# Transposes of the gated hidden rows read as float32r instead of float32, in a cross-attention and mixture-of-experts kernel

## The chip, the cores and the metric

The kernel runs on 1 core of one Trainium2 chip. The metric is the device time of one execution in microseconds (us); lower is better. TensorE multiplies, VectorE, ScalarE and GpSimd work on tiles, SyncE and GpSimd issue the transfers.
## What is computed

The reference adds a two-layer graph attention to x (4 graphs of 512 rows, 512 columns) and then an expert layer. What matters here is the second part:

```python
def _swiglu(h):
    g, u = jnp.split(h, 2, axis=-1)
    return jax.nn.silu(g) * u
...
xt = x.reshape(-1, H)                       # 2048 rows, H = 512
cw = _combine_weights(xt, gate_w)           # 4 of 16 experts for each row
for e in range(E):
    a = _swiglu(xt @ expert_up_w[e].T)      # I = 352 columns after the gate
    out = out + cw[:, e:e + 1] * (a @ expert_down_w[e].T)
out = out + _swiglu(xt @ shared_up_w.T) @ shared_down_w.T
```

The kernel normalizes x ahead of this, and adds the result to x.

## The kernel before

The engines run separate programs, written out by hand, that meet at semaphores. The order of work on each engine is the order of its code.

**Attention, 0 to about 484 us.** Eight units (graph, layer) of 32 tiles. VectorE makes scores (`slope_step`, `score_step`), GpSimd subtracts the maximum (`from_max`), TensorE transposes (`transpose_step`), ScalarE takes the exponential, TensorE mixes (`mix_step`). Each head needs a row broadcast over the partitions in `t_sb`; SyncE writes rows to memory and reads them back (`rows_out`, `row_in`), two heads ahead. At unit 2, head 5, the same queue also writes zeros to the 128 padding rows of `xn_rows` and `out` from `zrow` (L435 to L437), in pieces of a quarter of a row. At the very start VectorE reduces the attention vectors into `wa` and then signals `wa_ready` (L956), for which TensorE's and SyncE's first work waits.

**Experts, from about 484 us.** Each step is one tile of 128 rows with one set of weights. There are 32 shared steps (16 tiles, two halves of the shared expert) and then the routed slots, whose expert is read from a table. Weights and inputs are split into a high and a low float32r part, and each product is three: high by high, high by low, low by high. For one step s:

- `up` (L1588 to L1590): 24 products of 352 columns, from `xT_hi`, `xT_lo` and the weights in `split`.
- ScalarE takes silu of the first half (`sg`). In the shared part GpSimd multiplies it by the second (L585), in the routed part VectorE does (L1314). The result is `hid`, 128 rows by 352.
- `turn_hidden` (L1613): three transposes bring `hid` into bank 0 of `f_ps`, with 128, 128 and 96 columns of it as the weights and the identity `ident` as the moving operand.
- ScalarE makes `hidT_hi` of it (L853, L854, or L866, L867), VectorE (L1322) or GpSimd (L589) `hidT_lo`.
- `down` (L1603 to L1605): nine products of 512 columns. VectorE weighs the rows (L1332), and GpSimd scatters them to `out` with an accumulating transfer (L631).

TensorE's order in the routed part is down of slot r, `turn_hidden` of slot r + 1, up of slot r + 2, four transposes of the next inputs (L1575). So the gated rows of a slot are turned right between a down and an up. Where a slot's expert is a new one, ScalarE and VectorE also split a further expert's weights in three pieces (L841, L1308), between their work for the slot.

## Time and profile before

| | us |
|---|---|
| median of 3 runs | 1237.05 |
| lowest and highest | 1235.32, 1238.05 |
| the profiled execution, its own time | 1236.98 |
| its span, first to last instruction | 1235.3 |

| engine | busy, us | share of the span |
|---|---|---|
| TensorE products | 1182.8 | 96% |
| TensorE weight loads | 1086.5 | 88% |
| VectorE | 800.9 | 65% |
| ScalarE | 578.3 | 47% |
| GpSimd | 663.2 | 54% |

The chain that ended last lies on TensorE for 75% of the span and on VectorE for 11%. PE stands for TensorE's products, PEld for its weight loads, which run beside the products; DVE is VectorE, ACT ScalarE, POOL GpSimd, SPq SyncE's queue of transfers. L1613 is line 1613 of the kernel. A record of a product runs to the end of its results, so that consecutive records overlap; the chain of waits shows how long each held the path. The profile writes float32 for both formats of a TensorE operand.

### The profile page before, as it was taken

Reading aid. Unit: us, or ns where it says so; the run is one execution under the profiler, and the core shown is the slowest. Engines: PE = TensorE matmul, PEld = TensorE weight load, DVE = VectorE, ACT = ScalarE, POOL = GpSimd, SP = SyncE. Lnnn points to the kernel's source line nnn. Section 1 sums busy time; section 2 is a strip of 40 time slices with the busy share of each in tenths; the row PEclk is TensorE's granted clock in tenths of the full one; section 3 lists DMA queues with packets and bytes.
Section 4 is the critical chain, followed back from the end, with each engine's and each line's share of the span. In section 5 each row is a group of like instructions: output and inputs, shape, how many; then the busy total and the mean of one; then the engine's idle time right before and its main releaser. Section 6 shows DMA issues by size and latency. Waiting matters only on the chain.

```text
span 1235.3 us, 26120 instructions
## 1 busy us (share of the span) xinstructions
PE 1182.8 (96%) x7801; PEld 1086.5 (88%) x7802; DVE 800.9 (65%) x1688; ACT 578.3 (47%) x1310; POOL 663.2 (54%) x793
## 2 busy tenths in 40 slices
PE   4989999999999998999999989999999999999996
PEld 1978999898999998999998889999999999999896
DVE  5889799987988778308979254443555545454642
ACT  2567677576757677334333343322333333342431
POOL 3776567555555656245544645454555555555552
PEclk9989999998999989899999999999999999999998
DMA  6311121311221241611111264554665656665543
GB/s 199 107 38 44 35 63 53 97 51 36 70 74 39 67 182 44 213 18 21 24 18 18 48 200 96 140 146 79 147 150 140 157 140 157 146 151 145 144 77 59
DMA packets 50685, 118.35 MB, mean 96 GB/s; under 512 B 10800, under 2 KB 11824, under 8 KB 50608
## 3 DMA queue, kind: packets, MB, share of 16 engines
q0 software_dynamic: 18832, 43.26, 19.1%
q1 hardware_dynamic: 31776, 74.10, 17.8%
q8 instruction: 43, 0.70, 0.2%
q14 instruction: 34, 0.28, 0.1%
HBM read 85.23 MB, written 32.11 MB: 95 GB/s over the span
## 4 chain that ended last, share of the span: by engine, by line
PE 75%; DVE 11%; issue 5%; POOL 2%; ACT 2%; DMA 2%; DVEq 1%; ACTq 0%; SPq 0%; POOLq 0%
PE o_ps L1407 13%; PE o_ps L1588 8%; PE o_ps L1589 8%; PE o_ps L1590 8%; PE tr_ps L1392 7%; PE f_ps L1603 5%; PE f_ps L1605 5%; PE f_ps L1604 5%; DVE attention L1009 3%; PE f_ps L1613 2%; PE tr_ps L1575 2%; PE tr_ps L1588 1%; PE tr_ps L1589 1%; PE tr_ps L1590 1%; DMA out_rows<-t_sb,sidx 1%
## 5 line engine op out<-in xcount | busy, mean ns | idle before, releaser
L483 POOL TENSOR_SCALAR attention<-attention,mx 128x512 f32<-128x512 f32 x256 | 189.1, 742 | 170.1 <-DVE mx L1009 168.0
L1588 PE MATMUL o_ps<-split,xT_hi 128*128 (+1 forms) x720 | 241.8, 336 | 3.8 <-DVE xT_lo L1318 3.1
L1589 PE MATMUL o_ps<-split,xT_hi 128*128 (+1 forms) x720 | 233.8, 325 | 0.0
L1590 PE MATMUL o_ps<-split,xT_lo 128*128 (+1 forms) x720 | 232.6, 323 | 0.0
L631 POOL DMA_INDIRECT out_rows<-t_sb,sidx x72 | 121.1, 1682 | 168.7 <-DVE t_sb L1332 101.7
L694 ACT ACTIVATE attention<-tr_ps 128x512 f32<-128x512 f32 x256 | 153.1, 601 | 121.6 <-PE tr_ps L1392 119.9
L998 DVE SCALAR_TENSOR_TENSOR f_ps<-f_ps,scol,t_sb 128x512 f32<-128x512 f32 x256 | 180.7, 752 | 11.7 <-ACT f_ps L687 7.1
L1392 PE MATMUL tr_ps<-ident,attention 128*128 128x128 f32 x1024 | 163.4, 284 | 11.5 <-POOL attention L483 10.7
L1314 DVE TENSOR_TENSOR hid<-sg,o_ps 128x352 f32<-128x352 f32 x73 | 38.0, 520 | 188.1 <-ACT sg L845 187.7
L1407 PEld LDWEIGHTS o_ps<-feat_even,attention 128*128 128x128 f32 x1024 | 135.3, 203 | 11.5 <-issue 9.7
L1588 PEld LDWEIGHTS o_ps<-split,xT_hi 128*128 128x128 f32 x720 | 135.9, 189 | 7.7 <-issue 6.8
L1392 PEld LDWEIGHTS tr_ps<-ident,attention 128*128 128x128 f32 x1024 | 127.0, 160 | 15.3 <-POOL attention L483 13.8
L1407 PE MATMUL o_ps<-feat_even,attention 128*128 128x65 f32 x1024 | 137.4, 280 | 0.0
L1407 PEld LDWEIGHTS o_ps<-attention 128*128 128x128 f32 x1024 | 131.9, 196 | 5.2
L1589 PEld LDWEIGHTS o_ps<-split,xT_hi 128*128 128x128 f32 x720 | 136.2, 189 | 0.0
L1590 PEld LDWEIGHTS o_ps<-split,xT_lo 128*128 128x128 f32 x720 | 136.1, 189 | 0.0
L1603 PE MATMUL f_ps<-split,hidT_hi 128*128 (+3 forms) x312 | 130.3, 418 | 3.8 <-POOL hidT_lo L590 3.8
L1407 PE MATMUL o_ps<-attention 128*128 128x65 f32 x1024 | 131.9, 273 | 0.0
L845 ACT ACTIVATE sg<-o_ps 128x352 f32<-128x352 f32 x73 | 34.0, 466 | 207.8 <-PE o_ps L1590 207.8
L1009 DVE CUSTOM_DVE_ANT_0 attention<-f_ps,attention 128x512 f32<-128x512 f32 x192 | 128.9, 681 | 3.4 <-POOL attention L529 3.1
L1605 PE MATMUL f_ps<-split,hidT_lo 128*128 (+3 forms) x312 | 123.8, 397 | 0.0
L1604 PE MATMUL f_ps<-split,hidT_hi 128*128 (+3 forms) x312 | 122.9, 394 | 0.0
(251 smaller groups left out, 2204.6 us busy)
## 6 DMA issues: line engine op xcount, KB each, us to landing
w_stage<-in_experts SPq DMA_DIRECT2D x36, 704.0 KB, 5.6
t_sb<-t_rows SPq DMA_DIRECT2D x64, 256.0 KB, 3.2
w_stage<-in_experts SPq DMA_DIRECT2D x18, 768.0 KB, 6.6
x_sb<-in_x SPq DMA_DIRECT2D x4, 1024.0 KB, 7.0
out_rows<-x_sb SPq DMA_DIRECT2D x4, 1024.0 KB, 5.8
xn_rows<-x_sb SPq DMA_DIRECT2D x4, 1024.0 KB, 4.7
out_rows<-t_sb POOLq DMA_DIRECT2D x16, 256.0 KB, 4.0
out_rows<-t_sb,sidx POOLq DMA_INDIRECT x72, 4.8
```

Of the source, the lines that this page charges most:

```text
L483: nc.gpsimd.tensor_scalar(ring[:, r % RING, :], ring[:, r % RING, :], -1.0, mx[:, r % RING:r % RING + 1], ALU.mult, ALU.add).then_inc(shif ...
L694: nc.scalar.activation(eT[:, r % RING_T, :, :], tr_ps[:, r % 2, :, :], ACT.Exp).then_inc(exp_ready, 1)
L998: nc.vector.scalar_tensor_tensor(z_ps[:, r % 2, :], t_ps, scol[:, u % 2, c, h:h + 1], t_sb[:, q % 2, :], ALU.add, ALU.min).then_inc(z_read ...
L1009: nc.vector.tensor_tensor_reduce(out=ring[:, slot, :], in0=z_ps[:, r % 2, :], in1=masks[UNITS[u][0]][:, c, :], scale=1.0, scalar=3.0e38, o ...
L1392: last = nc.tensor.transpose(tr_ps[:, r % 2, m, :], ring[:, r % RING, m * P:(m + 1) * P], ident[:])
L1407: last = nc.tensor.matmul(mix_ps(q)[:, c, :], eT[:, r % RING_T, m, :], feats[u % 2][:, m, h, :], start=(m == 0), stop=(m == NC - 1))
L1588: nc.tensor.matmul(bank, xT_hi[:, i, k, :], hi, start=(k == 0), stop=False)
L1589: nc.tensor.matmul(bank, xT_hi[:, i, k, :], lo, start=False, stop=False)
L1590: last = nc.tensor.matmul(bank, xT_lo[:, i, k, :], hi, start=False, stop=(k == KC - 1))
L1603: nc.tensor.matmul(f_ps[:, 2, :], hidT_hi[0:rows, c, :], hi, start=(first and c == 0), stop=False)
L1604: nc.tensor.matmul(f_ps[:, 2, :], hidT_hi[0:rows, c, :], lo, start=False, stop=False)
L1605: last = nc.tensor.matmul(f_ps[:, 2, :], hidT_lo[0:rows, c, :], hi, start=False, stop=(final and c == DC - 1))
```

## The change

The transposes of `turn_hidden` get operands of type float32r: `hid_r`, another name for the memory of `hid`, and `ident_r`, a float32r copy of the identity that VectorE makes before it signals `wa_ready`. The result in `f_ps` is written through a float32r view and read as float32, as before. `hid` is still written as float32. Since `ident_r` takes 512 bytes of each partition, `zrow` is halved from 128 to 64 columns and the padding rows are written in sixteen pieces.

```diff
@@ -137,6 +137,7 @@
+        ident_r = sb("ident_r", [P, P], f32r)
@@ -208,7 +209,9 @@
-        hid = sb("hid", [P, I])
+        with nc.sbuf_tensor("hid", [P, I], f32) as hid:
+            pass
+        hid_r = sb("hid_r", [P, I], f32r)
@@ -216,7 +219,7 @@
-        zrow = sb("zrow", [PADS, D // 4])
+        zrow = sb("zrow", [PADS, D // 8])
@@ -433,8 +436,8 @@
-                            for a in range(0, D, D // 4):
-                                sp.dma_start(rows[T:T + PADS, a:a + D // 4], zrow[:]).then_inc(pads_out, 16)
+                            for a in range(0, D, D // 8):
+                                sp.dma_start(rows[T:T + PADS, a:a + D // 8], zrow[:]).then_inc(pads_out, 16)
@@ -636,7 +639,7 @@
-                    pool.wait_ge(pads_out, 128)
+                    pool.wait_ge(pads_out, 256)
@@ -953,6 +956,8 @@
+            dve.wait_ge(consts, 1)
+            then(nc.vector.tensor_copy(ident_r[:], ident[:]))
             dve.sem_inc(wa_ready, 1)
@@ -1610,7 +1615,7 @@
-                    last = nc.tensor.transpose(f_ps[0:rows, 0, c * P:(c + 1) * P], hid[:, c * P:c * P + rows], ident[:])
+                    last = nc.tensor.transpose(f_ps[0:rows, 0, c * P:(c + 1) * P].bitcast(f32r), hid_r[:, c * P:c * P + rows], ident_r[:])
```

On SyncE, at unit 2, head 5 of the attention, this stood before. `t_sb` is the broadcast of one head's row, `t_rows` the rows of the next unit:

```order
L391 DMA t_sb<-t_rows 128x512 x7
L433 DMA gate_sb<-in_gateT 128x4x16
L437 DMA xn_rows<-zrow 128x128 x4
L437 DMA out_rows<-zrow 128x128 x4
L391 DMA t_sb<-t_rows 128x512
L383 DMA t_rows<-st_sb 8x512
L391 DMA t_sb<-t_rows 128x512 x3
```

And this stands there after the change:

```order
L394 DMA t_sb<-t_rows 128x512 x7
L436 DMA gate_sb<-in_gateT 128x4x16
L440 DMA xn_rows<-zrow 128x64 x8
L440 DMA out_rows<-zrow 128x64 x8
L394 DMA t_sb<-t_rows 128x512
L386 DMA t_rows<-st_sb 8x512
L394 DMA t_sb<-t_rows 128x512 x3
```

The queue has eight writes more ahead of the next broadcast and of the next unit's rows; nothing else of it has moved.

On VectorE, at the start of the program, before:

```order
L953 TENSOR_TENSOR prod<-w_sb,att_bc 128x512 [waits w0_in]
L954 TENSOR_REDUCE wa<-prod 128x8 [waits setup_dve]
L953 TENSOR_TENSOR prod<-w_sb,att_bc 128x512 [waits setup_dve]
L954 TENSOR_REDUCE wa<-prod 128x8 [waits setup_dve]
L960 BN_STATS stats<-x_sb 128x6 [waits setup_dve,x_in0]
L960 BN_STATS stats<-x_sb 128x6 [waits x_in0] x3
```

and after:

```order
L956 TENSOR_TENSOR prod<-w_sb,att_bc 128x512 [waits w0_in]
L957 TENSOR_REDUCE wa<-prod 128x8 [waits setup_dve]
L956 TENSOR_TENSOR prod<-w_sb,att_bc 128x512 [waits setup_dve]
L957 TENSOR_REDUCE wa<-prod 128x8 [waits setup_dve]
L960 CAST ident_r<-ident 128x128 [waits consts,setup_dve]
L965 BN_STATS stats<-x_sb 128x6 [waits setup_dve,x_in0]
L965 BN_STATS stats<-x_sb 128x6 [waits x_in0] x3
```

The cast stands between the second reduction and the statistics, ahead of the signal `wa_ready`. On TensorE no instruction has moved; the three transposes only have other operands.

## Rows read from the trace of the kernel before

**Rows 1.** Chain of waits, whole span: shares by line.

```profile
by line: PE o_ps L1407 13.2%; PE o_ps L1588 8.0%; PE o_ps L1589 7.7%; PE o_ps L1590 7.6%; PE tr_ps L1392 6.9%; issue 5.4%; PE f_ps L1603 5.0%; PE f_ps L1605 5.0%; PE f_ps L1604 4.9%; DVE attention L1009 2.9%; PE f_ps L1613 2.3%; PE tr_ps L1
```

**Rows 2.** Stretches: length, PE busy (records), granted clock, DMA share, GB/s.

```profile
484.00:712.00 228.00, 221.33 (x1297) 0.98 0.23 54
712.00:1235.30 523.30, 506.14 (x2961) 0.99 0.56 134
```

**Rows 3.** One slot at 896 us: chain (start, us), then timeline of PE, PEld.

```profile
896.38 0.33 PE f_ps L1613 x3
896.71 0.17 PE o_ps L1588
...
896.22 0.49 PE L1613 MATMUL f_ps<-ident,hid 128*128 128x128 f32 x3
896.44 0.19 PEld L1588 LDWEIGHTS o_ps<-split,xT_hi 128*128 128x128 f32 x1
896.55 0.19 PEld L1589 LDWEIGHTS o_ps<-split,xT_hi 128*128 128x128 f32 x1
```

**Rows 4.** Records of line L1613: count, ns min/median/max, first and last start.

```profile
L1613 PEld LDWEIGHTS f_ps<-ident,hid x315: 123/138/228, 505.6 to 1220.8; 128*128 128x128 f32 x105, 128*96 128x96 f32 x53
L1613 PE MATMUL f_ps<-ident,hid x315: 270/272/421, 505.7 to 1220.9; 128*128 128x128 f32 x105, 128*96 128x128 f32 x53
```

**Rows 5.** Records of a float32 line (L1463) and of two float32r lines.

```profile
L1463 PE MATMUL f_ps<-w_sb,ctx_sb x32: 592/595/1220, 14.2 to 305.6; 128*128 128x512 f32 x32
L1566 PE MATMUL f_ps<-entry,row_hot x64: 277/281/387, 622.5 to 676.4; 128*128 128x256 f32 x64
L1566 PEld LDWEIGHTS f_ps<-entry,row_hot x64: 186/188/192, 622.3 to 676.3; 128*128 128x128 f32 x64
L1603 PE MATMUL f_ps<-split,hidT_hi x312: 387/397/632, 509.9 to 1220.0; 128*128 x72, 96*128 x36, 128*128 128x512 f32 x32, 96*128 96x512 f32 x16
```

**Rows 6.** Weight loads before 16-column products: float32 transposes (L1452), ordinary float32 (L1476).

```profile
172.96 0.32 PEld L1452 LDWEIGHTS f_ps<-ident,st_sb 16*128 16x128 f32 x4 [0.17 <-issue]
523.30 0.97 PEld L1476 LDWEIGHTS f_ps<-gate_sb,x_sb 128*128 128x128 f32 x8
L1476 PEld LDWEIGHTS f_ps<-gate_sb,x_sb x128: 186/192/337, 273.5 to 546.5; 128*128 128x128 f32 x128
```

**Rows 7.** Chain in a slot with a new expert, and TensorE's wait there.

```profile
766.46 0.34 PE f_ps L1613 x3
...
772.68 0.48 DVE hid L1314
...
773.97 0.42 PE o_ps L1588
...
PE o_ps L1588 <- DVE xT_lo L1318: 3.1, 15, 0.2
```

**Rows 8.** Chain at 645 to 654.5 us, the entry tables: shares by line.

```profile
by line: DVE entry L1262 25.7%; DVE slot_hot L1259 17.1%; DVE row_hot L1255 13.7%; PE f_ps L1566 12.9%; DVE entry L1261 10.3%; DVE entry L1263 9.0%; issue 5.9%; PE f_ps L1603 2.4%; PE f_ps L1604 2.4%; PE tr_ps L1589 1.7%; PE tr_ps L1590 1.7
```

**Rows 9.** Timeline of VectorE and TensorE at the start; the cast of tri.

```profile
9.91 0.69 DVE L954 TENSOR_REDUCE wa<-prod 128x8 f32<-128x512 f32 x1
10.75 1.01 PE L1439 MATMUL f_ps<-ctx_sb,wa 128*16 128x512 f32 x1 [10.75 <-DVEq L956]
11.09 0.69 DVE L960 BATCH_NORM_STATS2 stats<-x_sb 128x6 f32<-128x512 f32 x1 [0.50 <-DMA x_sb<-in_x]
L1206 DVE CAST tri_r<-tri x1: 228/228/228, 587.0 to 587.0; 128x128 fp32r<-128x128 f32 x1
```

**Rows 10.** SyncE's issues at 168 to 173 us; landing of L391; ScalarE's read.

```profile
168.66 1.98 SPq L437 DMA_DIRECT2D xn_rows<-zrow  x4
...
172.96 0.33 SPq L391 DMA_DIRECT2D t_sb<-t_rows  x1
DMA to landing us min/median/max: 3.0/3.2/5.6
180.10 0.60 ACT L687 ACTIVATE f_ps<-t_sb 128x512 f32<-128x512 f32 x1
```

## The prediction

> **What bounds the kernel now.** I read the chain of waits first, since it says which engine's work sets the end. The line that the change rewrites, the transposes of the gated rows (L1613), holds 2.3% of the chain over the whole span [rows 1]; 2.3% of 1235.3 us is 28.4 us. The stretch table comes next. From 484 us on, TensorE is busy 221.3 of 228.0 us and 506.1 of 523.3 us, at a granted clock of 0.98 and 0.99 of full speed, that is at the 2.4 GHz level [rows 2]. So time that leaves TensorE there leaves the kernel, as long as nothing else is late. Then one ordinary slot: the last down product ends at 896.38, the three transposes hold the chain for 0.33 us, and the first up product takes over at 896.71 [rows 3]. One group of three therefore costs 0.33 us, 110 ns a transpose. The line has 315 records, which is 105 groups [rows 4]. 28.4 us over 0.33 us says that 86 of them lie on the chain; 19 lie beside some other work that is later.
>
> **Transposes, step by step.** A transpose is a weight load of the rows and a product that moves the identity through. Which of the two sets the 110 ns? The load record lasts 138 ns and the product record 272 ns [rows 4], but both hold a fixed latency that overlaps the neighbours, so I take slopes.
>
> Products first. In plain float32 a product of 512 columns takes 595 ns and our 128 columns 272 ns: 323 ns over 384 columns, 0.84 ns a column. In the short format 512 columns take 397 ns and 256 columns 281 ns: 116 ns over 256, 0.45 ns a column [rows 4, 5]. Carried down to 128 columns the short format would read 281 - 58 = 223 ns, 49 ns under the 272. If the format alone sets the moving rate, a transpose occupies the array for 110 - 49 = 61 ns.
>
> Loads next, because a shorter product uncovers the load of the next one. The trace has two rates. Four transposes of 16 columns, whose products are too short to matter, have their loads in 0.32 us; with a last record of 138 ns, as in [rows 4], they are (0.32 - 0.138) / 3 = 61 ns apart. Eight ordinary float32 loads before 16-column products stand (0.97 - 0.192) / 7 = 111 ns apart [rows 6]. So a transposing load is 61 ns and an ordinary one 111 ns. The ordinary load lasts 192 ns in float32, and 188 ns in the short format [rows 5, 6]: the format doesn't change it, so I hold the 61 ns to belong to the transpose and to stay. I choose this as the likeliest reading, though no row shows a transpose in the short format.
>
> A load begins when the product before it begins. At the end of the group this matters: the first up product's load starts at 896.44, the next one at 896.55, 0.11 us later [rows 3]. Today that 111 ns is hidden behind the third transpose's own 110 ns. With a transpose of 61 ns it is not: the first up product starts 111 ns after the third transpose, whatever the format. The group becomes 61 + 61 + 111 = 233 ns where it was 330: **97 ns less**, not 147.
>
> Now where the groups lie. There are 15 slots in which a new expert's weights are split. There the chain leaves TensorE at the end of the third transpose (766.46 + 0.34), goes to ScalarE's copy and its split, then VectorE's splits, the gate product, the x split, and comes back at 773.97 [rows 7]; the wait at its end stands 15 times. In these the end of the third transpose counts, 3 x 49 = 147 ns earlier; the other group of such a slot is beside the chain. 15 x 0.147 = 2.2 us. The other 71 groups give 71 x 0.097 = 6.9 us. Between about 622 and 676 us VectorE's entry tables pace the loop: of the 9.5 us from 645 on, 76% of the chain is VectorE's [rows 8]. A faster TensorE makes the half of these seven groups that is on the chain wait there: 0.35 us lost. Transposes in all: **-8.8 us**.
>
> **The cast of the identity.** It is one 128x128 cast on VectorE, as the one of tri, 228 ns [rows 9]. It stands behind the second reduction (9.91 + 0.69 us) and ahead of the signal for which TensorE's first product waits, which starts at 10.75 [rows 9]. ScalarE, SyncE's round trip of the rows and the features all hang on that product, so I count it fully: +0.25 us with its own completion wait. The statistics queued behind it wait for x until 11.09 anyway. ident itself is filled by GpSimd in the first 2 us, so its wait costs nothing.
>
> **The zero rows.** The eight writes become sixteen of half the width. SyncE needs 1.98 us for four, 0.50 us each [rows 10]; eight more are 4.0 us on its queue. No row shows a 64-column write. If issue went by bytes alone, the eight more would add 0; if it is a fixed cost, 4.0 us. I take the fixed cost, since the broadcast of four times the bytes issues in 0.33 us [rows 10]. Queued behind them is a row broadcast into t_sb, at 172.96 now. It would go out at about 176.75 and land 3.2 us later, at 179.9; ScalarE reads it at 180.10 [rows 10]. So the 3.9 us of slack is just used up: 0 to 0.5 us, I take +0.15. The wait count of 256 is long reached when the gathers begin. Gating still writes plain float32 on the same engines, at no change.
>
> **The sum.** Profiled execution 1236.98 us (span 1235.3 and 1.7 around it, 0.07 under the median 1237.05): 1236.98 - 8.8 + 0.25 + 0.15 = **1228.6 us**.
>
> **A rule that speaks against it.** The 61 ns load rests on narrow transposes of 16 rows. The Trainium skill, page "TensorE: Matmul & The Clock Gate", section "LDWEIGHTS (loading the stationary operand)", gives a load as its columns over 1.2 GHz, which would be 107 ns for 128 columns of any kind. By it, the ordinary load's 111 ns agrees and the transposing load's 61 ns does not. By that rule the change would give the result of the first rival below.
>
> **Rivals.** (1) **Load bound.** The product gets short but the load turns into the ordinary one: transposes are 111 ns apart, the third load with its 96 columns 96/128 of that, 83 ns, and then the first up load 111 ns. 111 + 83 + 111 = 305 against 330, 25 ns x 86 = 2.1 us, 1235.3 us. For it: 188 ns loads are all that the short format has shown [rows 5]. Against: plain float32 has 192 ns too and drops to 138 ns in a transpose.
>
> (2) **Nothing changes.** A transpose moves 32-bit words through, and its product may take the same two steps a column whatever the type says: 272 ns stays. Then only the two small costs remain, 1237.4 us. For it: no row parts format from transpose in a product; the 0.84 ns slope fits both kinds of float32. The Trainium skill, page "TensorEngine Tiling (Array Packing)", section "Restrictions and Gotchas", lists one transpose mode for FP32 and FP32R input together; no run here shows it yet.
>
> (3) **The other side.** The new type loses the quick transpose and is run as an ordinary float32 product is: two records for each. 222 ns instead of 110, 336 ns more a group, 86 x 0.336 = 28.9 us, 1266 us. It decides as soon as the line has 630 records. Against: the short products have one record each.
>
> (4) **More than I take.** If the first up load were hidden after all, a group saves 147 ns: 86 x 0.147 = 12.6 us, 1224.8 us. Against: the load spacing in [rows 3].
>
> **Chances.** Forecast 0.48 (it covers 1226 to 1231.5, and a product that gains only a part, 1232 to 1234); load bound 0.15; nothing changes 0.28; slower 0.06; more 0.03. Of the load-bound case some falls beyond 0.2% (2.5 us, about what a measurement of this kernel can tell from no change). Faster: 0.48 + 0.03 + 0.06 = 0.57; same 0.09 + 0.28 = 0.37; slower 0.06. The range must reach the case of no change with its two costs and the spread of the runs: 1226 to 1238.4. The likeliest case's own range is 1226 to 1231.5.
>
> **What would show it.** Step by step: the product record of the transposes at about 223 ns (272: rival 2; 630 records: rival 3); their load at 138 ns (188: rival 1); 0.23 us a group on the chain; a first up product that starts 0.11 us after the third transpose; PE's wait for the hid rows and xT_lo in new-expert slots no longer than now plus 0.1 us; ident_r's cast near 10.6 us and TensorE's first product near 11.0; the t_sb broadcast at about 176.8 us. I am wrong if TensorE turns out to wait for the gather, the scatter or the splits by what it saved, or if the granted clock falls.

## The result and the profile after

| | before | after |
|---|---|---|
| median of 20 runs each, us | 1237.41 | 1234.34 |
| lowest and highest, us | 1232.92, 1243.24 | 1232.02, 1238.91 |
| profiled execution, us | 1236.98 | 1236.07 |
| its span, us | 1235.3 | 1234.4 |

The ratio after to before is 0.997, with a 95% interval of 0.9957 to 0.9983. Timed again in a later comparison the same kernel had 0.9959 (0.9942 to 0.9976). So the change makes the kernel faster, by 3 to 5 us. The forecast was 1228.6 us, 8.4 us less than the profiled execution of before; the time fell into the range, but the forecast gain came to less than half.

The records of the changed line (they answer to [rows 4]), and of the lines beside it in the timeline of one slot (they answer to [rows 3]; columns: start and length in us, engine, line, operation, count):

```profile
L1618 PEld LDWEIGHTS f_ps<-ident_r,hid_r x315: 123/138/228, 508.1 to 1218.6; 128*128 128x128 f32 x105, 128*96 128x96 f32 x53
L1618 PE MATMUL f_ps<-ident_r,hid_r x315: 222/228/282, 508.2 to 1218.7; 128*128 128x128 f32 x105, 128*96 128x128 f32 x53
```

```profile
895.75 0.36 PE L1618 MATMUL f_ps<-ident_r,hid_r 128*128 128x128 f32 x3
895.95 0.39 PE L1593 MATMUL o_ps<-split,xT_hi 128*128 x1
896.18 0.32 PE L1594 MATMUL o_ps<-split,xT_hi 128*128 x1
...
895.52 0.45 PEld L1618 LDWEIGHTS f_ps<-ident_r,hid_r 128*128 128x128 f32 x3
895.91 0.19 PEld L1593 LDWEIGHTS o_ps<-split,xT_hi 128*128 128x128 f32 x1
896.02 0.19 PEld L1594 LDWEIGHTS o_ps<-split,xT_hi 128*128 128x128 f32 x1
```

There are still 315 records, their product record went from 272 to 228 ns, their load record stayed at 138 ns. The three products now take 0.36 us to the end of the last instead of 0.49. The first up product (L1593) starts at 895.95 and the second only at 896.18, 0.23 us later. This gap is not new, as it was 241 ns before; what has grown is the one in front of it, from T3 to the first up product, from 27 to 71 ns. The starts of the single records, as medians of the 105 groups, say it in ns (the last column is a median of its own, not the sum of the others):

```
                 T1-T2  T2-T3  T3-up1  up1-up2  up2-up3   T1 to up3
before             113    108      27      241      161         651
after               63     63      71      235      161         593
96 columns first    63     64      85      234      160         604
```

T is a transpose, up an up product; the last row is a kernel of a later section. T1 to up3 is 58 ns shorter, and from the end of the last down product to the end of the first or the second up product it is 60 or 59 ns; the prediction had 97. The single loads of the slot above start at 895.519 (beside the last down product), 895.752, 895.841, then the up loads at 895.913 and 896.022. Each load starts when the one ahead of it has run: 89 ns after a load of 128 columns of `hid_r`, 72 ns after the one of 96, 109 ns after the ordinary one.

I also took the periods of the loop, from the first transpose of one group to the first of the next, medians in us:

| | number | before | after |
|---|---|---|---|
| shared steps, sum of 31 periods | 31 | 212.68 | 211.01 |
| last shared to first routed | 1 | 7.10 | 6.67 |
| ordinary routed slots | 43 | 6.720 | 6.667 |
| slots between ordinary and new | 13 | 6.920 | 6.919 |
| slots with a new expert | 16 | 7.256 | 7.252 |

The gain between these two traces is 1.7 us in the shared part, 0.4 at the seam and 43 x 0.053 = 2.3 in the ordinary slots, 4.4 us in all. Of the seam's 0.4 only 0.06 can be put down to the change: that one period is 6.73 us in the trace of the costs alone, with float32 transposes, and 7.46 and 7.54 us in two traces with float32r ones. So the change gives about 4.0 us. The medians of the other 29 slots gain nothing. The stretches (they answer to [rows 2]; length, PE busy, PEld, DVE, ACT, POOL, granted clock, DMA share, GB/s) show 4.8 us less TensorE work:

```profile
484.00:712.00 228.00, 220.70 (x1294) 206.11 (x1293) 135.24 (x282) 85.29 (x235) 108.02 (x129) 0.96 0.24 54
712.00:1234.00 522.00, 501.97 (x2965) 460.38 (x2963) 252.89 (x413) 178.43 (x348) 272.33 (x297) 0.99 0.58 134
```

506.14 + 221.33 = 727.47 before, 501.97 + 220.70 = 722.67 after. The chain of the whole span can't be set beside [rows 1]: it now runs through the scatter for a tenth of the span:

```profile
by line: PE o_ps L1412 12.6%; DMA out_rows<-t_sb,sidx 9.9%; issue 8.2%; PE tr_ps L1397 6.5%; PE o_ps L1593 5.9%; PE o_ps L1594 5.4%; PE o_ps L1595 5.4%; PE f_ps L1608 3.8%; PE f_ps L1610 3.8%; PE f_ps L1609 3.8%; DVE attention L1014 3.2%; P
```

There are two reasons. Around 900 us the releaser inferred for the weighing is a transfer that landed at nearly the same time as the product for which it really waited: the weighing at 896.15 starts 0.24 us after the end of the last down product, about as at the end of the kernel (0.26). From about 1034 us on the scatters are late in earnest, as the next paragraphs show.

**The end is late.** GpSimd issues the scatter of a slot when VectorE has weighed it, and only when the scatter before it has landed. Here are the last weighing and the last scatter before:

```profile
1221.09 0.75 DVE L1332 TENSOR_SCALAR t_sb<-f_ps,w_tab 128x512 f32<-128x512 f32 x1 [0.98 <-PE f_ps L1605]
1222.72 1.60 POOL L631 DMA_INDIRECT out_rows<-t_sb,sidx  x1 [2.73 <-DVE t_sb L1332]
```

and after:

```profile
1218.96 0.76 DVE L1337 TENSOR_SCALAR t_sb<-f_ps,w_tab 128x512 f32<-128x512 f32 x1 [0.99 <-PE f_ps L1610]
1221.82 1.60 POOL L634 DMA_INDIRECT out_rows<-t_sb,sidx  x1 [1.83 <-issue]
```

The weighing comes 2.13 us earlier, the scatter only 0.90 us. It is issued 2.86 us after the start of its weighing instead of 1.63, so 1.2 us of the gain are lost behind TensorE. The backlog begins at the 43rd routed slot, whose scatter, issued at 1022.07, landed 11.5 us later (8.8 us for the same slot before). In the 29 slots behind it the scatters are issued 2.9 to 9.5 us after their weighings, where 1.6 to 5.2 was usual before. The spread of all the landings of that line, before and after:

```profile
DMA to landing us min/median/max: 4.4/4.8/8.8
DMA to landing us min/median/max: 4.6/4.9/11.5
```

The same delay of the last scatter behind its weighing, in the other traces with groups of normal length:

| kernel | last scatter behind its weighing, us |
|---|---|
| costs alone (float32) | 1.63 |
| transposes alone | 3.65 |
| 96 columns first | 2.62 |
| after, again | 2.87 |
| inputs too, two traces | 4.48, 4.02 |
| scores too | 2.98 |
| scores filled | 1.64 |

Six of the seven other traces with float32r groups of this length end 1 to 3 us late in this way, and neither of the two with float32 groups, before and costs alone. That the shorter groups bring the backlog on is not shown, as the seventh, the filled one, hasn't got it.

**The stretch between attention and experts.** The first hidden transpose after comes 2.5 us later than before (508.2 against 505.7 us), though the last attention tile begins 0.3 us earlier. Between these two points the stretches 490 to 500 us read, before and then after:

```profile
490.00:500.00 10.00, 7.08 (x41) 6.97 (x41) 8.07 (x9) 5.67 (x7) 2.17 (x2) 0.69 0.47 139
490.00:500.00 10.00, 7.70 (x37) 7.70 (x38) 6.50 (x8) 5.80 (x7) 2.17 (x2) 0.53 0.48 143
```

The granted clock was 0.50 for 10.2 us before (from 493.9) and for 17.1 us after (from 490.5). That isn't the change's: the second trace of after has 10.2 us of it, and takes 24.7 us from the last attention tile to the first hidden transpose, as before did, where this one takes 27.4.

**The start.** The cast costs what was said, and hides behind something larger. VectorE's and TensorE's timeline after (they answer to [rows 9]; in brackets the idle time before and what ended it):

```profile
8.76 0.69 DVE L956 TENSOR_TENSOR prod<-w_sb,att_bc 128x512 f32<-128x512 f32 x1 [8.62 <-DMA att_bc<-in_an]
...
11.66 0.23 DVE L960 CAST ident_r<-ident 128x128 fp32r<-128x128 f32 x1
```

```profile
12.04 1.87 PE L1444 MATMUL f_ps<-ctx_sb,wa 128*16 128x512 f32 x2 [12.04 <-DVEq L961]
```

TensorE starts 1.29 us later than before (10.75). Of that 1.03 us are the transfer of `att_bc`, which landed that much later in this execution (VectorE's first product at 8.76 instead of 7.73), and 0.26 the cast. In four further traces TensorE's first product starts at 10.33, 11.22, 11.25 and 11.69 us, with the cast or without it: the landing decides. From VectorE's first product it is 3.02 us in the three traces without the cast at this place and 3.28 us in the three with it, so the 0.26 us are the cast's.

SyncE's queue at the zero rows (it answers to [rows 10]):

```profile
170.14 0.32 SPq L394 DMA_DIRECT2D t_sb<-t_rows  x1
170.50 0.44 SPq L436 DMA_DIRECT2D gate_sb<-in_gateT  x1
170.98 3.83 SPq L440 DMA_DIRECT2D xn_rows<-zrow  x8
174.85 4.72 SPq L440 DMA_DIRECT2D out_rows<-zrow  x8
179.61 0.43 SPq L394 DMA_DIRECT2D t_sb<-t_rows  x1
```

Eight writes take 3.83 and 4.72 us, 0.48 to 0.59 us each: the issue is a fixed cost, as taken. This execution runs 2.3 us late at that place, so the broadcast at 179.61 stands for about 177.3 on the clock of before, 0.5 us later than forecast. VectorE's slope work that reads it started 0.67 us late and had made that good one tile further on.

### The profile page after: what moved, and what is told of

Same layout as the page of the kernel before. It is cut to its first block, busy times and chain, and to the rows that moved or that the text cites. A ratio compares the mean times of both kernels' runs of the same rounds, so it can differ in the third digit from the quotient of the medians.

```text
span 1234.4 us, 26130 instructions
## 1 busy us (share of the span) xinstructions
PE 1176.3 (95%) x7801; PEld 1082.8 (88%) x7802; DVE 799.0 (65%) x1689; ACT 578.1 (47%) x1310; POOL 671.1 (54%) x793
## 4 chain that ended last, share of the span: by engine, by line
PE 62%; DVE 12%; DMA 10%; issue 8%; POOL 4%; DVEq 1%; ACT 1%; POOLq 0%; SPq 0%; ACTq 0%
PE o_ps L1412 13%; DMA out_rows<-t_sb,sidx 10%; PE tr_ps L1397 7%; PE o_ps L1593 6%; PE o_ps L1594 5%; PE o_ps L1595 5%; PE f_ps L1608 4%; PE f_ps L1610 4%; PE f_ps L1609 4%; DVE attention L1014 3%; PE tr_ps L1593 2%; PE tr_ps L1594 1%; DVE f_ps L1003 1%; PE tr_ps L1595 1%; PE tr_ps L1580 1%
## 5 line engine op out<-in xcount | busy, mean ns | idle before, releaser
L1593 PE MATMUL o_ps<-split,xT_hi 128*128 (+1 forms) x720 | 240.6, 334 | 5.6 <-DVE xT_lo L1323 4.5
L1003 DVE SCALAR_TENSOR_TENSOR f_ps<-f_ps,scol,t_sb 128x512 f32<-128x512 f32 x256 | 180.8, 752 | 10.2 <-ACT f_ps L690 5.5
L1397 PE MATMUL tr_ps<-ident,attention 128*128 128x128 f32 x1024 | 162.9, 284 | 12.0 <-POOL attention L486 11.3
L1593 PEld LDWEIGHTS o_ps<-split,xT_hi 128*128 128x128 f32 x720 | 136.0, 189 | 7.8 <-issue 6.9
```

The costliest lines, as they stand in the source:

```text
L1003: nc.vector.scalar_tensor_tensor(z_ps[:, r % 2, :], t_ps, scol[:, u % 2, c, h:h + 1], t_sb[:, q % 2, :], ALU.add, ALU.min).then_inc(z_read ...
L1397: last = nc.tensor.transpose(tr_ps[:, r % 2, m, :], ring[:, r % RING, m * P:(m + 1) * P], ident[:])
L1593: nc.tensor.matmul(bank, xT_hi[:, i, k, :], hi, start=(k == 0), stop=False)
```

## The experiments

Slot periods are those of the table above. Where "ratio" stands, it is to the kernel before in the same comparison. The labels of lines move by a few from kernel to kernel.

### The costs alone, and the transposes alone

The first kernel is after with the float32 transposes back; the cast and the sixteen writes stay.

```diff
-                    last = nc.tensor.transpose(f_ps[0:rows, 0, c * P:(c + 1) * P].bitcast(f32r), hid_r[:, c * P:c * P + rows], ident_r[:])
+                    last = nc.tensor.transpose(f_ps[0:rows, 0, c * P:(c + 1) * P], hid[:, c * P:c * P + rows], ident[:])
```

> The kernel after the change with the old operands put back in the three transposes (float32 hid and ident), while the cast of the identity at the start and the sixteen writes of zeros stay. It measures what these two cost by themselves. Theory A (the shortfall lies in the transposes: a group gave 61 ns instead of 97, and slots with a new expert gave nothing): the costs are as forecast, 0.4 us, so the time is that of before to within 1 us, ratio 1.000 to 1.001. Theory B (the shortfall lies in the costs: the start came 1.3 us later and the broadcast behind the zeros was late): ratio 1.0015 to 1.003, 2 to 4 us slower than before.

Measured: ratio 1.000 (0.9981 to 1.0018), 12 runs; periods 6.72, 6.919 and 7.255 us, as before. The costs are too small to see in the time, whose interval leaves room for 2.2 us at most, and the loop doesn't know of them.

The second is before with the float32r transposes (the same edit of `hid` and of the transpose as in the change, not shown again), the identity's copy put into the memory of `ctx_sb` late in the attention, so that `zrow` stays wide and nothing is cast at the start.

```diff
-        ctx_sb = sb("ctx_sb", [P, N])
+        with nc.sbuf_tensor("ctx_sb", [P, N], f32) as ctx_sb:
+            pass
+        ident_r = sb("ctx_r", [P, N], f32r)[:, 0:P]
...
+                if r == R * (NU - 1) + 9:
+                    dve.wait_ge(consts, 1)
+                    then(nc.vector.tensor_copy(ident_r, ident[:]))
```

> The kernel before with float32r transposes and neither cost: the float32r identity lies in the memory of the context tile, free by then, and is made by VectorE late in the attention part; the zeros keep their eight writes. Theory A: the gain is that of the groups alone, 31 x 0.07 + 43 x 0.053 + 0.5 = 4.9 us from the slot periods of the two profiles, ratio 0.9960 (0.9950 to 0.9975). Theory B, with the costs worth 2 to 4 us: ratio 0.9945 or less.

Measured: ratio 0.9972 (0.9951 to 0.9992); periods 6.667, 6.92 and 7.255 us, shared part 210.92 us. That is after without its costs, and it isn't faster than after. So the missing 5 us were not eaten by the cast or by the writes: the transposes themselves give less than forecast, and this kernel too ends late, with its last scatter 3.65 us behind the weighing.

### The group issued twice, in either format

Two kernels issue the three transposes twice, one on top of before, one on top of after, by the same edit.

```diff
-                for c in range(DC):
+                for c in (0, 1, 2, 0, 1, 2):
```

> The kernel before with each group of three transposes issued twice (the second writes the same values again). An ordinary routed slot has a period of 6.72 us now. Both theories: products of 110 ns pace float32 transposes, so three more are 0.33 us and the period becomes 7.05 us. In slots with a new expert (periods of 6.92 and 7.26 us): if VectorE's weigh and splits pace them, as theory A has it, the 7.26 stays below 7.35; if the end of the transposes does, it becomes 7.6.

> The kernel after with each group of three float32r transposes issued twice. It measures what another transpose costs in the short format when no other product hides its load. Theory A (the load of 128 rows that a transpose needs is 88 ns, 72 ns for 96 columns): 88 + 88 + 72 = 248 ns more, period 6.67 -> 6.92 us. The prediction's own figure (load and product 61 ns each): 183 ns more, 6.85 us. If the short format were no shorter: 330 ns, 7.00 us.

Measured, medians in us, in each cell once and then twice:

| | float32: before, twice | float32r: after, twice |
|---|---|---|
| ordinary slots | 6.720, 7.03 | 6.667, 6.896 |
| shared part, 31 periods | 212.68, 221.25 | 211.01, 217.25 |
| new-expert slots | 7.256, 7.133 | 7.252, 7.25 |
| whole kernel, one execution, twice | 1261.49 | 1250.7 |

Three more float32 transposes cost 0.31 us, 103 ns each; three more float32r ones 0.229 us, 76 ns each (0.201 us and 67 ns in the shared part). The forecast's 61 ns is under both, an ordinary load's 111 ns above both.

The row of new-expert slots is the test of the other step. A group that is 0.31 us longer does not lengthen them at all; they are even 0.12 us shorter, for a reason that stays open. So the end of the third transpose isn't what they wait for.

### Two ladders: what a transposing load takes

Thirty more transposes ahead of each group, in five sets of six, whose results are not used. In float32r, on after:

```diff
+                for k, m in ((P, P), (P, 64), (P, 32), (64, P), (16, P)):
+                    for n in range(6):
+                        nc.tensor.transpose(f_ps[0:m, 0, 0:k].bitcast(f32r), hid_r[0:k, 0:m], ident_r[0:k, 0:k])
```

> After plus thirty further float32r transposes ahead of each group, in five sets of six, written to the same bank and not used: 128 rows by 128 columns of hid_r, 128 by 64, 128 by 32, 64 by 128, 16 by 128 (rows by columns that are loaded; the identity that is moved has as many columns as there are rows). Read by the spacing of the loads within a set. Theory A, the transposing load paces the group and its time goes by what is loaded: 89 ns at 128 by 128 as in the changed kernel, and with the 72 ns seen there for 96 columns a slope of 0.53 ns a column, so 55 ns at 64 columns, and at 32 columns no less than the product's own 58 ns (0.45 ns a column times 128). Rival B, the spacing of 89 ns is not the load's but a fixed cost of each pair of load and product: about 89 ns in all five sets. Rival C, it is the moving side that sets it: 89 ns in the first three sets, less with 64 rows and 61 ns with 16 rows. If rows and columns both count, 64 rows by 128 columns stands between 61 and 89 ns and 16 rows by 128 columns at 61 ns.

In float32, on before, the same with `hid` and `ident`:

```diff
+                for k, m in ((P, P), (64, P), (32, P), (16, P), (64, 64)):
+                    for n in range(6):
+                        nc.tensor.transpose(f_ps[0:m, 0, 0:k], hid[0:k, 0:m], ident[0:k, 0:k])
```

> Before plus thirty further float32 transposes ahead of each group, in five sets of six, not used: 128 rows by 128 columns, 64 by 128, 32 by 128, 16 by 128, 64 by 64 (rows by columns loaded; rows is also the number of columns moved). The float32r ladder had 86, 86 and 83 ns between loads of 128 columns with 128, 64 and 16 rows, and 56 ns between loads of 64 columns, while the four float32 transposes of 16 rows that the prediction used (L1452) stand 62 ns apart. Theory A, the load goes by its columns in both formats and the 62 ns are those of a short run of four, whose first product waits: within a set of six the 16, 32 and 64 row sets settle at 83 to 86 ns, the 64 by 64 set at 55 to 60 ns. Rival B, the float32 load of a transpose is the quicker one and float32r costs the load 22 ns: 61 to 63 ns throughout the 16 and 32 row sets, about 61 ns in the 64 row set too. The first set is held by its products at 108 to 110 ns in either.

Median spacing of the loads within a set, over 105 sets, in ns (rows x columns loaded; where the product is the longer one, it paces):

| loaded | float32r | float32 |
|---|---|---|
| 128 x 128 | 86 | 108 (its product) |
| 64 x 128 | 86 | 62 |
| 32 x 128 | not run | 60 |
| 16 x 128 | 83 | 62 |
| 128 x 64 | 56 | not run |
| 64 x 64 | not run | 56 |
| 128 x 32 | 60 (its product) | not run |

Two sets of the same shape can be read in the timeline. The first row is the 64 x 128 set in float32, the second the one in float32r:

```profile
817.65 0.44 PEld L1613 LDWEIGHTS f_ps<-ident,hid 64*128 64x128 f32 x6 [0.17 <-issue]
```

```profile
810.46 0.57 PEld L1618 LDWEIGHTS f_ps<-ident_r,hid_r 64*128 64x128 f32 x6
```

By the prediction's own way of reading, with a last record of 0.14 us: (0.44 - 0.14) / 5 = 60 ns, and (0.57 - 0.14) / 5 = 86 ns. In float32r the rows don't matter (16, 64 and 128 rows: 83 to 86 ns). In float32 the 60 to 62 ns hold through a whole set of six, and for 64 rows as for 16. For 128 rows in float32 the sets say nothing, as their products pace them, but the real group behind them does: its second load starts 62 ns after its first, and 83 ns in the float32r ladder. This is the rival of the last expectation, not the theory: the 61 ns of [rows 6] were neither a matter of the few rows nor of a short run of four. The format makes the difference. A transposing load of 128 columns takes 24 ns more in float32r, although its record is 138 ns long in both.

### The short transpose first

```diff
-                for c in range(DC):
+                for c in (DC - 1, 0, 1):
```

> After, with the transpose of 96 columns first instead of last. Theory A, each load holds up the next one for its own time (89 ns for 128 columns, 72 ns for 96) and only the first load of a group is hidden: the last transpose's load of 128 columns now stands ahead of the first up load, 89 + 89 + 109 = 287 ns against 89 + 72 + 109 = 270 ns, so an ordinary slot is 17 ns longer, 6.684 against 6.667 us. Rival B, a fixed cost of each pair: no difference, 6.667 us. The whole kernel moves by 1 to 2 us at most, less than one look can tell.

Measured: an ordinary slot 6.677 us, 10 ns more instead of the expected 17; T1 to up3 604 against 593 ns, 11 ns more. The third row of the table of starts shows where: the gap from T3 to the first up product grows from 71 to 85 ns, since T3's load now has 128 columns. A fixed cost for each pair of load and product would have left it alone. The one execution, 1234.02 us, tells nothing of a difference that small.

### The next inputs in float32r too

The same change for the four transposes of the next inputs.

```diff
+        slot_r = [xg_r[:, 0, :], xg_r[:, 1, :], x_r[:, 0, :], x_r[:, 1, :]]
...
-                rows_in = slot_x[i if b is None else b]
+                rows_in = slot_r[i if b is None else b]
...
-                    last = nc.tensor.transpose(tr_ps[:, i, k, :], rows_in[:, k * P:(k + 1) * P], ident[:])
+                    last = nc.tensor.transpose(tr_ps[:, i, k, :].bitcast(f32r), rows_in[:, k * P:(k + 1) * P], ident_r[:])
```

> After, with the four transposes of the next inputs (out to tr_ps, from xg or x_sb) in float32r as well. Before, such a group is four times 110 = 440 ns. Theory A, transposing loads of 89 ns and then a down load of 109 ns: 3 x 89 + 109 = 376 ns, 64 ns less in each slot where TensorE paces: ordinary slots 6.60 us instead of 6.667, routed part 3 to 4 us shorter, shared part 16 groups x 0.064 = 1 us shorter, new-expert slots 7.25 us as before; whole kernel 4 us below the changed kernel, ratio to before 0.994. Theory of the prediction, loads of 61 ns: 3 x 61 + 109 = 292 ns, 148 ns less, ordinary slots 6.52 us. Rival, the inputs are hidden behind the gather or the split of x: nothing changes.

Measured: 1232.28 us, ratio 0.9938 (0.9914 to 0.9961). The starts of the four are 60, 64 and 85 ns apart and 83 ns to the down product, where they were 108 to 109 and 28; from the first of the four to the second down product it is 594 instead of 670 ns. An ordinary slot takes 6.577 us, 0.090 less than after, more than the expected 0.064 and less than the 0.148 of 61 ns loads. New-expert slots go to 7.18 us: TensorE waits there for VectorE's `xT_lo`, which is made from just these transposes. That it comes earlier for this reason I argue only. The shared part gains nothing (211.2 us), against the 1 us expected: the line runs for 74 groups from 711 us on, and for none in it.

Two more runs of one comparison, the changed kernel and this one side by side:

> The changed kernel itself, timed beside the two others of this call: 1234 us, ratio to before 0.997.

> The kernel that also turns the next inputs in float32r, timed again beside the changed kernel on one chip. Theory A (four transposes 60, 64, 85 and 83 ns apart and then a down load, 74 ns less a group by the starts seen in its trace): 4 to 6 us below the changed kernel, ratio to before 0.993. Rival, the first comparison was luck of two different chips: the two within 1.5 us.

Measured: after 1234.63 us, ratio 0.9959 (0.9942 to 0.9976); with the inputs 1232.65 us, 0.9943 (0.9922 to 0.9964). The difference is 2 us, not 4 to 6, and the intervals overlap. The slots say more than the times: the routed part takes 488.2 us in both traces with the inputs, 492.6 and 495.1 us in both of after. Some goes back at the seam from the shared to the routed part, whose period is 7.54 and 7.25 us instead of 6.67, and 1.2 to 1.6 us at the end, where the last scatter stands 4.48 and 4.02 us behind its weighing instead of 2.87. It is the fastest version of the study, by a little.

### The scores in float32r too, and what the clock did

The same again for the four transposes of each attention tile, on after without the inputs.

```diff
-                    last = nc.tensor.transpose(tr_ps[:, r % 2, m, :], ring[:, r % RING, m * P:(m + 1) * P], ident[:])
+                    last = nc.tensor.transpose(tr_ps[:, r % 2, m, :].bitcast(f32r), ring_r[:, r % RING, m * P:(m + 1) * P], ident_r[:])
```

> After, with the four transposes of each attention tile (L1397, 256 groups) in float32r as well. Theory A, 440 -> 376 ns a group as for the inputs; the chain share of that line before, 6.9% of 1235.3 = 85 us, over 0.44 us says that 194 of 256 groups are on the chain, so up to 194 x 0.064 = 12 us less, and ratio to before 0.988. Rival, VectorE paces the attention at nearly the same rate (408 of 472 us busy, with fixed gaps between its instructions) and takes over: 0 to 4 us less than the changed kernel. I take about 5 us.

Measured: 1261.17 us, ratio 1.0185 (1.0158 to 1.0212), slower, against both sides of the expectation. The transposes do what was expected of them: they start 95, 87 and 86 ns apart instead of 115, 109 and 109. The time of each attention unit, from the first transpose of one to the first of the next, shows where it goes wrong (us; the last to its last tile):

```
unit                       0     1     2     3     4     5     6     7
after                   65.5  59.2  46.2  59.1  51.5  58.3  58.1  52.9
scores too              69.0  70.5  45.4  58.0  54.3  57.3  56.8  64.3
scores too, one twice   71.1  73.0  47.1  59.5  57.0  58.9  58.8  67.4
```

Units 2, 3, 5 and 6 gain 0.8 to 1.3 us each. Units 0, 1 and 7 lose 3.5, 11.3 and 11.4. (Unit 4 is 51.5 to 56.4 us between executions of one and the same kernel.) In the last kernel, which is tried below, units 2, 3, 5 and 6 take 0.4 to 0.9 us more than in after, so its fifth transpose more than fills the time. The stretches of the two kernels at 100 to 130 us, first after:

```profile
100.00:110.00 10.00, 9.23 (x83) 8.57 (x81) 10.00 (x25) 8.75 (x22) 6.69 (x10) 1.00 0.14 45
110.00:120.00 10.00, 9.60 (x76) 8.20 (x77) 9.50 (x24) 6.45 (x14) 8.21 (x13) 1.00 0.13 37
120.00:130.00 10.00, 10.00 (x80) 9.24 (x79) 7.53 (x18) 4.91 (x13) 3.47 (x6) 1.00 0.08 29
```

then with the scores in float32r, from 80 us on:

```profile
80.00:90.00 10.00, 8.85 (x56) 7.21 (x56) 9.16 (x24) 7.83 (x15) 7.97 (x10) 0.83 0.08 29
90.00:100.00 10.00, 7.73 (x69) 7.32 (x68) 6.88 (x18) 6.14 (x17) 8.61 (x13) 0.96 0.20 58
100.00:110.00 10.00, 10.00 (x56) 10.00 (x56) 8.29 (x20) 6.54 (x16) 5.30 (x8) 0.50 0.17 49
110.00:120.00 10.00, 10.00 (x56) 10.00 (x55) 7.08 (x16) 4.57 (x12) 6.02 (x10) 0.50 0.11 26
120.00:130.00 10.00, 10.00 (x54) 9.56 (x53) 5.88 (x14) 5.87 (x13) 4.50 (x7) 0.50 0.10 29
```

The granted clock is 0.50 there, the 1.2 GHz level, for 34 us (99 to 133); ahead of it TensorE was busy 8.85 and 7.73 of 10 us, after had 8.82 and 8.92. While the clock is low TensorE is the slowest engine, busy 10 of 10 us with 54 to 56 products where after has 76 to 83. The same comes again from 458 to 512 us. In the units in which the clock stays at or near 1.00 the kernel is faster.

Unit 0 belongs to the same account, though its stretches print 1.00: the mixing products stand 213 ns apart in its first part, as they do from 100 to 130 us at 0.50, and 112 ns apart once the clock is up. This rise comes at 71.9 us here, at 50.2 us in after, and between 35.0 and 50.2 us in all twelve traces with float32 score transposes. Unit 0 goes with it: 61.0 us where the rise is at 35.0, 65.5 where it is at 50.2, 69.0 here. So the loss goes with the clock in all three units.

Whether it is so because TensorE has less to do was tried with the first of the four transposes issued twice, which fills the time again:

```diff
-                for m in range(NC):
+                for m in (0, 0, 1, 2, 3):
```

> The kernel with float32r score transposes, with the first of each tile's four transposes issued twice, so that TensorE does five of 85 ns in about the time of four float32 ones (430 against 440 ns). Theory A, the 1261 us of that kernel came from the granted clock alone, which fell to 0.50 from 100 to 132 us and from 456 us on once TensorE had less to do in the stretches that VectorE paces: with the time filled, the clock is again near 0.98 of full speed on average and the time within 4 us of the changed kernel, 1230 to 1238 us. Rival B, the float32r transposes themselves disturb the attention (their results come later, or the moved order of waits does): the time stays near 1261 us or above, as there is still more to do. Rival C, the fall hangs on something else at the same places: the clock stays near 0.95.

Measured: 1272.0 us (four executions, 1256.02 to 1279.8), ratio 1.0191 (1.0135 to 1.0247), mean granted clock 0.951 over the span. The first rise comes at 72.7 us, and the clock falls at the same places:

```profile
90.00:100.00 10.00, 8.14 (x72) 7.46 (x71) 6.89 (x18) 5.99 (x14) 9.01 (x13) 1.00 0.20 52
100.00:110.00 10.00, 10.00 (x58) 10.00 (x57) 8.97 (x22) 6.08 (x17) 4.49 (x6) 0.50 0.15 54
```

My theory asked for 1230 to 1238 us and falls in this form: filling the time with a fifth transpose doesn't bring the clock back. That the loss goes with stretches at 1.2 GHz is shown; what brings them on is not. A filler of another kind, an ordinary product or a float32 transpose, wasn't tried.

## Why the prediction was right and wrong

**Right: the path and the product.** 315 records stay, the product record of a transpose goes to 228 ns (223 forecast), so rivals 2 and 3 are out. The first up load is exposed, 109 ns to the load behind it (by the records of products the first up product starts 71 ns after T3, not the 110 that were to show it, and the second 235 ns after the first). The one transpose mode for both kinds of float32, which the Trainium skill lists in "TensorEngine Tiling (Array Packing)", section "Restrictions and Gotchas", does not make their times equal in this trace: 272 and 228 ns.

**Wrong: the term for the transposing load.** The step read "a transposing load is 61 ns and an ordinary one 111 ns", and "the format doesn't change it, so I hold the 61 ns to belong to the transpose and to stay". It measured 89 ns for 128 columns and 72 ns for 96. Put into the same sum, 89 + 72 + 109 = 270 ns instead of 61 + 61 + 111 = 233, the group saves 60 ns instead of 97, and 58 to 60 were measured. The form of the sum held, its size was off. The float32 ladder shows why: 61 ns was a true reading for float32, for six in a row and for 64 rows, and float32r has 86 ns. I had argued from the ordinary load, whose record is 192 and 188 ns in the two formats, and from a record of 138 ns. The record length is the same in both transposes and doesn't tell the spacing. The first rival, with 111 and 83 ns, had the right limit, the load, and too large a size: 25 ns a group. The truth lies between it and the forecast; that its 1235.3 us is so near the measured time is luck in part, as some of the gain was lost at the end. Its sign, a load record of 188 ns, could not have shown the spacing. The Trainium skill, page "TensorE: Matmul & The Clock Gate", section "LDWEIGHTS (loading the stationary operand)", gives a load as its columns over 1.2 GHz, an estimate of 107 ns for 128. That agrees with the ordinary loads alone (109 to 111 ns); both transposing ones measure less, 62 and 86 ns, and the measurement decides.

**Wrong: the new-expert slots.** Forecast: 15 slots that gain 147 ns each, 2.2 us, as their chain leaves TensorE at the end of the third transpose. Measured: 7.256 to 7.252 us, nothing, and nothing when the group was made 0.31 us longer. VectorE's timeline in after shows what paces them (the same columns as above):

```profile
766.93 0.75 DVE L1337 TENSOR_SCALAR t_sb<-f_ps,w_tab 128x512 f32<-128x512 f32 x1 [0.99 <-DMA out_rows<-t_sb,sidx]
767.60 1.62 DVE L1313 TENSOR_TENSOR split<-w_stage,split  x1
769.13 0.42 DVE L1327 TENSOR_TENSOR hidT_lo<-f_ps,hidT_hi 128x256 fp32r<-128x256 f32 x1
769.46 0.28 DVE L1328 TENSOR_TENSOR hidT_lo<-f_ps,hidT_hi 96x128 fp32r<-96x128 f32 x1
769.66 3.28 DVE L1313 TENSOR_TENSOR split<-w_stage,split  x2
772.86 0.51 DVE L1319 TENSOR_TENSOR hid<-sg,o_ps 128x352 f32<-128x352 f32 x1
773.29 0.68 DVE L1323 TENSOR_TENSOR xT_lo<-tr_ps,xT_hi 128x512 fp32r<-128x512 f32 x1
```

From the weighing of the rows at 766.93 to `xT_lo` VectorE works without a gap; `hidT_lo`, the one piece that needs the transposes, stands behind a split of 1.62 us and doesn't wait for them. The chain in [rows 7] went back through ScalarE by a release that came at nearly the same time. And TensorE, which reaches its wait earlier, waits there for longer, 4.5 us in all instead of the 3.1 of [rows 7]:

```profile
PE o_ps L1593 <- DVE xT_lo L1323: 4.5, 14, 0.3
```

The 13 slots beside them don't gain either. So about 75 groups gain, not 86: 31 shared, one seam, 43 ordinary. 75 x 0.058 = 4.4 us is what the forecast's 8.8 becomes, near the 4.0 of the periods.

**Wrong, and small: the entry tables.** Forecast: 0.35 us lost where VectorE makes them [rows 8]. The ten periods from the 19th shared step on go from 71.95 to 71.44 us, 0.051 each, as much as any other shared step. TensorE's wait there is 1.8 us in all after, and was 1.6 us before:

```profile
PE f_ps L1571 <- DVE entry L1268: 1.8, 3, 0.6
```

**Wrong: nothing else is late.** The prediction let time that leaves TensorE leave the kernel "as long as nothing else is late", and put the end at nothing. The last scatter comes 1.2 us later behind its weighing than before. In the second trace of after the scatters even hold TensorE up. VectorE's weighing waits for one to land, and TensorE then waits for VectorE:

```profile
1160.42 0.75 DVE L1337 TENSOR_SCALAR t_sb<-f_ps,w_tab 128x512 f32<-128x512 f32 x1 [2.27 <-DMA out_rows<-t_sb,sidx]
1166.92 0.43 PE L1618 MATMUL f_ps<-ident_r,hid_r 128*128 128x128 f32 x3 [1.03 <-DVE hid L1319]
```

The prediction had named this as a sign of being wrong, without a price.

**Right: the small costs.** The cast is 0.23 us long and moves TensorE's start by 0.26 (forecast 0.25). The writes are issued at a fixed cost each, and nothing of them lasts (forecast 0.15). The place of the broadcast, 176.75, was a slip: 172.96 + 4.0 is 176.96, and 172.96 - 168.66 = 4.30 us for the eight writes of [rows 10] is 0.54 each, which gives the 177.3 that came. The kernel with the costs alone is at 1.000.

**The sum again.** 1236.98 - 4.0 + 0.25 + 1.2 = 1234.4 us. The median of 20 is 1234.34, 3.1 below before's; the second comparison has 5.5. The profiled execution is at 1236.07. From its first to its last hidden transposes it is 4.6 us shorter than before; it begins them 2.5 us later, for the longer stretch at the low clock ahead of them, and loses the 1.2 us at the end.

## What to carry to other kernels

A row for one format is no row for another, even where the records of both are equally long: read how far apart instructions follow each other, in the same format and shape, and where no such row exists, keep the range open up to the next known spacing, here 111 ns. Making a product shorter gains only down to the spacing of its loads, so sum a group as its loads plus the first ordinary load behind it. For a step that is to gain on a chain, ask whether the engine at the chain's end has a gap in front of the piece that would come earlier; if it works back to back, the gain is nothing. And look behind the engine that gets faster: what it hands on goes through a queue here, and where that queue is a slot behind, the end doesn't move with the engine.

## What the runs showed of the hardware that I had not expected

- Transposing loads of 128 columns follow each other after 60 to 62 ns in float32 (sets of 16, 32 and 64 rows; 62 ns in one place with 128) and after 83 to 89 ns in float32r (16, 64 and 128 rows); 96 columns in float32r take 72 ns and 64 columns at most 56 ns. Ordinary loads of 128 columns take 109 to 111 ns in both formats.
- The same faster transposes are worth 3 to 5 us in the expert part and, added in the attention, cost about 27 us (1261.2 against 1234.3). The granted clock was 0.50 from 99 to 133 us and from 458 to 512 us, with 53 to 57 products in 10 us instead of 76 to 83; why it fell is open. At this level the float32r score transposes are 127 ns apart and the float32 ones 213 ns, against 87 and 109 ns at the other.
- Executions of one kernel differ by single stretches of this kind. In the second trace of after two routed slots, at 1158 to 1176 us, take 8.21 and 8.79 us instead of 7.24 and 7.25. VectorE waited 2.27 us for a scatter to land, TensorE then 1.0 us for the hid rows, and the granted clock was 0.79 from 1168 to 1176 us; that alone is 2.5 us, as much as the change brings to the ordinary slots.
- A scatter of 128 rows lands 4.8 us after its issue as a rule and 6 to 11.5 us after it for 12 or 13 of the 72; 29 slots of 6.67 to 7.25 us didn't fully take up the backlog behind the longest one.
